# Two sections of 20 and 12 tiles in place of 16 and 16, and the second layer norms on ScalarE behind the last pair

**Trace summary.** How to read it: one execution, slowest core, us unless ns; L and a number is a source line. 1 busy time by engine, 2 the same in 40 slices (tenths; PEclk the granted TensorE clock), 3 DMA queues, 4 the chain that set the end, 5 groups by cost and what they waited for, 6 DMA issues and landing times. The chain is left out here.

```text
span 911.2 us, 17352 instructions
## 1 busy us (share of the span) xinstructions
PE 820.6 (90%) x5220; PEld 456.6 (50%) x5221; DVE 656.3 (72%) x1783; ACT 476.7 (52%) x712; POOL 340.9 (37%) x452
## 2 busy tenths in 40 slices
PE   7969889999999999999999998899798998999800
PEld 4535533434444344434434342488565887888600
DVE  6427889999999999999999994278587222248654
ACT  3423356667656666666666667465422443444402
POOL 3423322111221112111221112374477577777622
PEclk9989989999999999999999999998899999999955
DMA  9785852686547755555424500343124565677573
GB/s 287 208 180 162 164 103 39 117 141 86 102 107 130 141 65 110 110 71 72 54 36 53 71 2 2 111 137 123 47 102 150 165 191 178 185 242 242 191 249 103
DMA packets 90409, 114.59 MB, mean 126 GB/s; under 512 B 9200, under 2 KB 70896, under 8 KB 90352
## 3 DMA queue, kind: packets, MB, share of 16 engines
q1 hardware_dynamic: 75728, 86.79, 44.9%
q0 software_dynamic: 7680, 21.11, 6.3%
q10 hardware_dynamic: 6944, 5.93, 2.0%
HBM read 62.74 MB, written 50.66 MB: 124 GB/s over the span
## 5 line engine op out<-in xcount | busy, mean ns | idle before, releaser
L667 ACT ACTIVATE work<-ps 128x1024 f32<-128x1024 f32 (+3 forms) x384 | 293.8, 809 | 159.9 <-PE ps L734 157.6
L638 POOL TENSOR_SCALAR_AFFINE_SELECT work<-work 128x512 f32<-128x512 f32 x128 | 81.2, 634 | 368.2 <-ACT work L667 368.2
L341 DVE TENSOR_REDUCE m_neg<-ps 128x1 f32<-128x512 f32 (+2 forms) x304 | 195.0, 683 | 10.5 <-PE ps L317 5.7
L337 DVE CUSTOM_DVE_ANT_0 ps<-ps,wgu 128x384 f32<-128x384 f32 (+1 forms) x256 | 154.2, 648 | 16.0 <-PE ps L317 15.5
L317 PE MATMUL ps<-stacks 96*128 96x512 bf16 (+3 forms) x528 | 145.0, 330 | 1.9 <-DVE m_neg L341 1.1
L734 PE MATMUL ps<-stacks 99*128 99x512 bf16 (+3 forms) x528 | 126.6, 329 | 7.4 <-PEq L377 5.3
L749 PE MATMUL ps<-work,vg 128*32 128x512 f32 (+3 forms) x1056 | 110.8, 497 | 0.4 <-POOL work L638 0.2
L1034 POOL DMA_INDIRECT z_back<-stacks,home x96 | 93.1, 970 | 39.3 <-issue 23.5
L317 PEld LDWEIGHTS ps<-stacks 96*128 96x128 bf16 x528 | 49.6, 98 | 93.3 <-DVE m_neg L341 30.9
L1469 PE MATMUL ps<-wgu,work 128*128 x384 | 91.1, 380 | 2.0 <-ACT work L1110 1.9
L1294 DVE TENSOR_TENSOR work<-work,ps 128x256 f32<-128x256 f32 x48 | 20.2, 420 | 92.1 <-ACT work L1116 92.1
(11 more groups left out here) (147 smaller groups left out, 1155.2 us busy)
## 6 DMA issues: line engine op xcount, KB each, us to landing
stacks<-qk_parts SPq DMA_DIRECT2D x132, 128.0 KB, 6.5
y_sorted<-wgu SPq DMA_DIRECT2D x8, 1560.0 KB, 8.0
work<-y_sorted SPq DMA_DIRECT2D x48, 260.0 KB
qk_parts<-work SPq DMA_DIRECT2D x32, 384.0 KB, 2.9
work<-z_back SPq DMA_DIRECT2D x32, 256.0 KB, 4.1
wgu<-qk_parts SPq DMA_DIRECT2D x60, 128.0 KB, 6.4
work<-in_xT SPq DMA_DIRECT2D x8, 512.0 KB, 4.5
work<-in_x SPq DMA_DIRECT2D x8, 512.0 KB, 4.3
```

Of the source, the lines that this page charges most:

```text
L337: dve.tensor_tensor_reduce(out=scores, in0=scores, in1=wide_mask[:, CH - w:], scale=-1.0, scalar=-NEG, op0=ALU.add, op1=ALU.min, accum_out ...
L341: dve.tensor_reduce(dst, ps[:, bank, 0:heads * w].rearrange("p (h k) -> p h k", h=heads), AX.X, ALU.max, negate=True).then_inc(reduced, 1)
L638: pool.affine_select(out=blk_, in_=blk_, compare_op=ALU.is_ge, fill=0.0, base=0, pattern=[[0, GH], [1, P]], channel_multiplier=-1).then_in ...
L667: act.activation(probs[:, s + 2 * pair:s + 2 * pair + 2, off:CH], ps[:, SCORE_BANK + 2 * pair:SCORE_BANK + 2 * pair + 2, off:CH], ACT.Exp, ...
```

**Timings so far.**

| what | before |
|---|---|
| time, median of 3 runs (range) | 915.61 us (914.77 to 919.04) |
| time of the profiled execution | 913.14 us |
| its span in the trace | 911.2 us |
| TensorE busy | 820.6 us (90%) |
| VectorE busy | 656.3 us (72%) |
| ScalarE busy | 476.7 us (52%) |
| GpSimd busy | 340.9 us (37%) |
| mean granted TensorE clock | 0.961 |
| L1034 `send_home`, x96 | 93.1 us busy, 970 ns each |
| L1026 `scatter`, x64 | 62.9 us busy, 983 ns each |
| L1469 gate and up matmuls of the pairs, x384 | 91.1 us busy, from 701.9 to 860.2 us |

**Reference program.**

```python
x = _layernorm(x + attention(x))                  # 16 heads of 16, causal
router_logits = x @ gate_w                        # 256 -> 16 experts
scores = sigmoid(router_logits)
_, selected = top_k(scores + expert_bias, 2)
top_scores = take_along_axis(scores, selected)
top_scores = top_scores / (top_scores.sum(-1) + 1e-20)
shared = silu(x @ shared_gate_w) * (x @ shared_up_w) @ shared_down_w
for e in range(16):                               # comb holds top_scores
    g, u = split(x @ experts_gate_up[e], 2)
    routed += comb[:, e] * (silu(g) * u @ experts_down[e])
x = _layernorm(x + shared + routed)               # the second norm
```

**Patch.** The 8 chunks are split 5 and 3, so section 0 has 20 tiles, 56 blocks and 28 pairs, and section 1 has 12 tiles, 40 blocks and 20 pairs. There are still 48 pairs. Section 0 has 40 y stores; of section 1's 24, 16 (before 12) are sent ahead of the pairs, and 8 stand behind the first four pairs. The places of section 0 are worked out one turn of the chunk loop later. The running count over tiles moves from a scan on VectorE to a chain of accumulating matmuls. The combine of section 0 begins at pair 34 (before 33) with one tile a turn (before four in three turns); tiles 16 to 19 follow behind the last pair without waiting for section 1. All second norms run on ScalarE behind its last pair (before, those of section 0 ran on VectorE beside the pairs), with the deviations on GpSimd behind its last pair; the last chunk's norm and store are done in two halves.

```diff
-SEC_TILES = TILES // SECTIONS
+SPLIT = (5, 3)
+SEC_TILES = [CT * c for c in SPLIT]
...
-            zs = [acc_all[:, SEC_TILES + 2 * r:SEC_TILES + 2 * r + 2, :] for r in range(ZS)]
+            zs = [y_all[:, 2 * r:2 * r + 2, :] for r in range(ZS)]
...
-            LAST_FROM = SEC_PAIRS + 9
-            SENT_BEFORE = 12
+            LAST_FROM = PAIR_AT[1] + 6
+            SENT_BEFORE = 16
+            PARTS = [(c, 0, CT) for c in range(CHUNKS - 1)] + [(CHUNKS - 1, 0, CT // 2), (CHUNKS - 1, CT // 2, CT)]
...
-                    for u in last_tiles(n):
-                        load_z(u)
+                    if LAST_FROM <= n < LAST_FROM + TILE_AT[1]:
+                        load_z(n - LAST_FROM)
...
-                store(0)
-                store(1)
+                for u in range(PAIRS - LAST_FROM, TILE_AT[1]):
+                    load_z(u)
                 z_complete(1)
-                for u in range(SEC_TILES, TILES):
+                for u in range(TILE_AT[1], TILES):
                     load_z(u)
-                    if u in (SEC_TILES + ZSLOTS, SEC_TILES + ZSLOTS + 2):
-                        store(2 + (u - SEC_TILES - ZSLOTS) // 2)
+                for c, low, high in PARTS[-2:]:
+                    sp.wait_ge(normed, CT * c + high)
+                    sp.dma_start(o_v[:, c * CT + low:c * CT + high, :], acc[c][:, low:high, :])\
+                        .then_inc(out_stored[c], 16)
...
                 for n in range(PAIRS):
                     send_home(n)
-                    for i in range(SENT_BEFORE + 2 * n, min(SENT_BEFORE + 2 * n + 2, SCATTERS)):
+                    for i in range(SENT_BEFORE + 2 * n, min(SENT_BEFORE + 2 * n + 2, SCATTERS[1])):
                         scatter(1, i)
-                    c, left = divmod(n - (LAST_FROM + 1), 3)
-                    if 0 <= c < SEC_CHUNKS and left == 0:
-                        second_deviation(c)
-                for c in range(SEC_CHUNKS, CHUNKS):
-                    second_deviation(c, shifted=True)
+                for k in range(len(PARTS)):
+                    second_deviation(k)
...
+                def second_norm(k):
+                    c, low, high = PARTS[k]
+                    act.wait_ge(rstd2_ready, k + 1)
+                    for t in range(low, high):
+                        act.activation(acc[c][:, t, :], acc[c][:, t, :], ACT.Identity,
+                                       scale=rstd2[c][:, t:t + 1], bias=shift2[c][:, t:t + 1]).then_inc(normed, 1)
+
                 staggered(act, [(0, turned), (1, silu), (3, result)], PAIRS, until=2)
...
+                for k, (c, low, high) in enumerate(PARTS):
+                    second_norm(k)
+                    if c < CHUNKS - 1:
+                        act.wait_ge(normed, CT * (c + 1))
+                        act.dma_start(o_v[:, c * CT:(c + 1) * CT, :], acc[c]).then_inc(out_stored[c], 16)
...
-                    link(dve.tensor_copy(run[0], ps[:, COUNT_BANK, SEC_TILES * E:].rearrange("p (t e) -> p t e", e=E)))
-                    at, s = 0, 1
-                    while s < SEC_TILES:
-                        dve.tensor_copy(run[1 - at][:, 0:s, :], run[at][:, 0:s, :]).then_inc(chain, 1)
-                        links[0] += 1
-                        link(dve.tensor_tensor(run[1 - at][:, s:SEC_TILES, :], run[at][:, s:SEC_TILES, :],
-                                               run[at][:, 0:SEC_TILES - s, :], ALU.add))
-                        at, s = 1 - at, 2 * s
-                    assert at == 0
-                    total = run[at][:, SEC_TILES - 1, :]
+                    total = ps[:, COUNT_BANK, SEC_TILES[g] * E:(SEC_TILES[g] + 1) * E]
...
-                for t in range(CHUNKS):
-                    residual(t)
-                    if t == SEC_CHUNKS + 2:
-                        up_to, ends, first_row = expert_ends(0)
-                        rows(0, up_to, first_row)
-                    if t >= 2:
+                for t in range(CHUNKS + 1):
+                    if t < CHUNKS:
+                        residual(t)
+                    if t == CHUNK_AT[1] + 2:
+                        ends, first_row = expert_ends(0)
+                        rows(0, first_row)
+                    if 2 <= t < CHUNKS:
                         route(t - 2)
...
-                for t in range(PAIRS + 2, LAST_FROM + 3 * (SEC_TILES + NORM_BEHIND) // 4 + 1):
-                    last_stage(t)
-                for u in range(SEC_TILES, TILES):
+                for u in range(min(PAIRS + 2 - LAST_FROM, TILE_AT[1]), TILES):
                     combine(u)
...
+                    pe.matmul(ps[:, COUNT_BANK, 0:ends], before_b[:, :], pb, start=True, stop=False)
+                    for t in range(1, SEC_TILES[g] + 1):
+                        mm = pe.matmul(ps[:, COUNT_BANK, t * E:ends], ones_b[:, :], pb[:, 0:ends - t * E],
+                                       start=False, stop=(t == SEC_TILES[g]))
+                    mm.then_inc(counted, 1)
```

More of the change, by code:

```diff
@@ L126, in early_share @@
     return list(range(round(slot * per), round((slot + 1) * per)))
-SECTIONS = 2
 CHUNKS = B * HALVES
-SEC_CHUNKS = CHUNKS // SECTIONS
-SEC_TILES = TILES // SECTIONS
[L134 to L137, removed]
+SPLIT = (5, 3)
+SECTIONS = len(SPLIT)
+SEC_TILES = [CT * c for c in SPLIT]
+SEC_BLOCKS = [t * TOPK + E for t in SEC_TILES]
+SEC_PAIRS = [n // 2 for n in SEC_BLOCKS]
+CHUNK_AT, TILE_AT, BLOCK_AT, PAIR_AT = [[sum(of[:g]) for g in range(SECTIONS + 1)]
+                                        for of in (SPLIT, SEC_TILES, SEC_BLOCKS, SEC_PAIRS)]
+MOST_TILES, MOST_BLOCKS = max(SEC_TILES), max(SEC_BLOCKS)
+PAIRS = PAIR_AT[SECTIONS]
 ROW = D + 4
@@ L140, with fills @@
 TRASHES = 12
-FILLS = SEC_BLOCKS // TRASHES
 ZSLOTS = 8
 ZS = 6
+def fills():
+    parts = []
+    for g in range(SECTIONS):
+        n = 0
+        while n < SEC_BLOCKS[g]:
+            at = (BLOCK_AT[g] + n) % TRASHES
+            size = min(TRASHES - at, SEC_BLOCKS[g] - n)
+            parts.append((g, n, at, size))
+            n += size
+    return parts
+FILLS = fills()
 def wait_count(eng, sem, value):
@@ L203, in build @@
         qk_parts = dram("qk_parts", (2, 3, B * D, N), BF16)
-        y_sorted = [dram(f"y_sorted{g}", (SEC_ROWS, ROW), F32) for g in range(SECTIONS)]
+        y_sorted = [dram(f"y_sorted{g}", (SEC_BLOCKS[g] * P, ROW), F32) for g in range(SECTIONS)]
         z_back = dram("z_back", (TRASH + TRASHES * P, D), F32)
@@ L229, in build @@
         iota_e = sb("iota_e", [P, E], F32)
-        iota_blk = sb("iota_blk", [P, SEC_BLOCKS], F32)
+        iota_blk = sb("iota_blk", [P, MOST_BLOCKS], F32)
         minus_half = sb("minus_half", [P, CT], F32)
@@ L616, in _ @@
                     step(i, i % STACKS)
[L617 to L620, removed]
+                    if i <= len(FILLS):
+                        g, n, at, size = FILLS[i - 1]
+                        sp.dma_start(y_sorted[g][n * P:(n + size) * P, :]
+                                     .rearrange("(b p) d -> p b d", p=P), blank[:, at:at + size, :]).then_inc(blank_stored, 16)
                 step(14, 14 % STACKS, load=False)
                 step(15, 15 % STACKS, more=False)
-                sp.wait_ge(blank_stored, 16 * SECTIONS * FILLS)
+                sp.wait_ge(blank_stored, 16 * len(FILLS))
             @blk.gpsimd
@@ L809, in build @@
         row_of = sb("row_of", [P, TOPK, TILES], U32)
-        block_expert = sb("block_expert", [P, SECTIONS * SEC_BLOCKS], U32)
+        block_expert = sb("block_expert", [P, BLOCK_AT[SECTIONS]], U32)
         with ExitStack() as c3:
@@ L834, in build, with by_tile @@
             gact = [wqk[:, r, :, :].rearrange("p c n -> p (c n)") for r in range(2)]
[L836 to L842, removed]
-            at = 2 * TE
[L844 to L852, removed]
+            TE = MOST_TILES * E
+            def by_tile(words, at, g):
+                return words[:, at:at + SEC_TILES[g] * E].rearrange("p (t e) -> p t e", e=E)
+            picks = small("picks", [P, TOPK * TE])
+            pick = [[by_tile(picks, TE * j, g) for j in range(TOPK)] for g in range(SECTIONS)]
+            at = 2 * TE
+            sorting = small("sorting", [P, at + MOST_BLOCKS + (2 * TOPK + 1) * MOST_TILES])
+            run = [[by_tile(sorting, TE * j, g) for j in range(2)] for g in range(SECTIONS)]
+            over_at = 4096
+            before_at = at
+            at += MOST_BLOCKS
+            row_f, top_s = [[sorting[:, at + k * TOPK * MOST_TILES:at + k * TOPK * MOST_TILES + TOPK * SEC_TILES[g]]
+                             .rearrange("p (j t) -> p j t", j=TOPK) for g in range(SECTIONS)] for k in range(2)]
+            at += 2 * TOPK * MOST_TILES
+            sum_s = [sorting[:, at:at + SEC_TILES[g]] for g in range(SECTIONS)]
             cnt = [bv_all[:, E * j:E * (j + 1)] for j in range(8)]
             cnt_i = [bv_all[:, E * (8 + j):E * (9 + j)].bitcast(I32) for j in range(2)]
-            pick_b = small("pick_b", [P, SEC_TILES, E], BF16)
```

(126 more changed lines are left out.)

36 lines of the change are left out of this document (7 added, 29 removed).

**Outcome.** Faster: a run takes 1.3% less time than it did.

The changed kernel takes 903.37 us (median of 9 runs, 901.84 to 904.44) against 914.36 us of the kernel before (10 runs): a ratio of 0.9871, with a 95% interval from 0.9853 to 0.9890. It is 1.3% faster, by 11 us. The profiled execution took 902.37 us, and its span is 900.6 us against 911.2 us.

A forecast was written before the change was run, and what follows sets the result against it. Three stretches in a row were taken to set the end: GpSimd's y stores, TensorE's pairs, VectorE's combines. 4 - 3 - 1 - 6.3 - 2 = -8.3 us, about 1 us held back, gave 908.5 us, range 903 to 916.

The forecast's parts named there:

- The start: Ahead of the first pair: 40 stores, the last issued near 699 us, bring the first pair to 706 us, +4 us.
- places that come behind the last chunk's residual: Section 0's places come some 7 us later, pairs begin near 713 us, about 921 us; slower by over 0.5%: 0.12.
- The pairs: Pairs on TensorE: fewer stores between results, -3 us, and fewer loads and no norms beside the last pairs, -1 us.
- The 3 us for GpSimd's stores between results: Pairs carrying two y stores each: ten filled the six result buffers, four fit into them, -3 us.
- The 1 us for lighter last pairs: Last pairs: fewer loads and no norms beside them, another -1 us.
- The combines: VectorE's tail: four tiles fewer behind the last results, tiles 16 to 19 in its idle time, -6.3 us.
- The last chunk's halves: End of the tail: last norm shrinks from four tiles to two, -1 us, its store halves, about -1 us.
- What was held back for the places: Places of section 0: about 1 us of the -8.3 us sum held back for them.

**Why the prediction missed the size.**

The forecast was 908.5 us, from a sum of -8.3 us of which 1 us was held back, against the 915.61 us then known of the kernel before. The direction held; the measured gain is 11.0 us, against 914.36 us. The forecast summed five terms.

**The start, forecast +4 us, measured +1.0: the step that failed.** The forecast let the 40 stores of section 0 begin where the 32 had begun, at 648.93 us, as long as the places were ready as early as before, and so put the first pair at 706 us. They began at 643.35 us, and the first pair's matmuls at 702.84 us. What it had wrong is what released the first store. In the kernel before that was not the places, which were written by 640.52 us, but GpSimd's last deviation of the first norm, which stands ahead of the stores in its program. Its row on GpSimd's timeline of the kernel before:

```profile
646.22 0.23 POOL L1005 TENSOR_SCALAR rstd<-moments 128x4 f32<-128x4 f32 x1 [11.75 <-DVE moments L1168]
```

It waited 11.75 us for the last chunk's residual and its moments, and these stood behind 8.2 us of counting on VectorE. The change puts the counting behind that residual, and the count itself takes 5.1 us (637.23 to 642.36) in place of 8.2. So the places came 1.8 us later and the stores 5.6 us earlier. The forecast had named places that come behind the last chunk's residual, some 7 us later, as what would make the kernel slower, about 921 us. They do come behind it, and that order is what moved the stores forward. With that order alone, in the kernel before, the first pair moved from 701.87 to 695.71 us and the time fell from 914.02 to 907.84 us. With the lighter counting, sections of 16 and 16 tiles and the old order the first pair came at 698.76 us.

That the stores would now set the start was right: TensorE waits 13.6 us for the first rows. Forecast were about 3 us for a store to land and 3 for the row load; the rows show 2.47 and 4.40. The Trainium skill, page "DMA: Bandwidth & Descriptors", section "Anatomy of one DMA — SWDGE (gpsimd) path", gives a GpSimd DMA 2.0 us plus its bytes at 436 bytes per ns; for the 133 KB of a store that is an estimate of 2.3 us, and the trace's 2.47 us agrees.

**The pairs, forecast -4 us, measured -5.1.** The 3 us for GpSimd's stores between results were about right: in the kernel before ScalarE waited 11.5 us for free result buffers, in the changed one not at all, and with 20 in place of 12 stores ahead in the kernel before, the pairs took 2.6 us less and the time fell by 3.4 us. The 1 us for lighter last pairs was too small: the kernel before lost 2.6 us over its last ten steps, the changed one none. With the old pace of loads and combines put back there, 1.95 us returned in the trace, and the time rose by 2.3 us, part of which is a start 1.4 us later that this does not explain.

**The combines, forecast -6.3 us, measured -6.3.** Tiles 16 to 19 fit into VectorE's idle time, which fell from 10.72 to 3.37 us.

**The last chunk's halves, forecast -2 us, measured -0.3.** ScalarE's norm did fall from 2.07 to 1.09 us and the wait for the last store got shorter, but the end of the block took 1.7 us more. With the chunk in one piece, 11.2 us passed from the last combine to the end, with halves 10.8.

**What was held back for the places, +1 us, was not needed.** They were written by 642.36 us, and the stores started at 643.35 us.

**The main cause of the measured outcome** is work taken out of the pairs' way, in two halves of like size, and not the shorter tail by itself. The pairs lost 5.1 us of disturbance: with more stores sent ahead alone they took 2.6 us less, and with the old pace of loads put back they lost 1.95 us again. And the counting left the path ahead of the pairs, by its later place and by the scan that it lost, which ended the shared expert 11.0 us earlier (689.29 in place of 700.31 us); the split spends this on eight more stores, so the first pair moves by only +1.0 us, and collects it as four fewer combines, -6.3 us. That the split by itself brings nothing beyond the noise was shown by time: with even sections and the same order, the kernel takes 903.79 us against 903.37. Its trace shows where the gain sits then, a start 5.8 us earlier and combines 6.3 us longer, though a lower clock had delayed that start. The single effects don't add up: with even sections and the old order the kernel still took only 905.01 us, so the order, worth 6.2 us in the kernel before, was worth about 1.2 us beside the lighter counting, a difference whose intervals overlap. No run changed the counting alone, so how much of the 11.0 us is the order and how much the lighter counting stays open.

**What to carry to other kernels.**

When a change moves a block of work within one engine's program, look at what stands behind it there: the 8.2 us of counting cost nothing for their own result and everything for the residual behind them, and through it another engine's first store. Price a shorter tail together with what feeds it, since here 6.3 us at the end had to be bought with 5.8 us of stores at the start. In the kernel before GpSimd fell behind by 1.81 us a pair (5.06 us of issue in steps of 3.25), and no pair lost more than 0.1 us by it before the 21st, when ScalarE's wait for a free buffer had grown to 4.3 us; so count the steps against the buffers.

**What the runs showed of the hardware that was not expected.**

TensorE's clock differs behind the last chunk's residual. Rows of TensorE's timeline in the kernel before (idle time and releaser in brackets):

```profile
650.39 1.09 PE L1406 MATMUL ps<-ident,v_home 128*128 128x128 f32 x8 [2.54 <-ACT v_home L1089]
654.75 3.78 PE L1433 MATMUL ps<-stacks,wsg 128*128 128x512 f32 x4 [3.26 <-ACT stacks L1094]
```

and of the same matmuls in the changed kernel:

```profile
646.25 1.98 PE L1420 MATMUL ps<-stacks,wsg 128*128 128x512 f32 x4 [1.38 <-ACT stacks L1096]
648.07 1.88 PE L1420 MATMUL ps<-stacks,wsu 128*128 128x512 f32 x4
```

After waits of 2.54 and 3.26 us four matmuls took 3.78 us, at a granted clock of 0.64 from 655 to 660 us, the lower level for most of it; after one wait of 1.38 us they took 1.98, at a granted clock of 1.00, the upper level, from 647 to 660. So about 1.8 us of the earlier end of the shared expert is clock. The Trainium skill, page "TensorE: Matmul & The Clock Gate", section "Part 1: The HAM clock gate (the "warmup" mystery)", names two levels, 1.2 and 2.4 GHz; the factor of 2.0 between 3.78 and 1.88 us agrees. The earlier residual by itself does not keep the clock up. With the counting moved behind it in the kernel before, and nothing else changed, the two waits became one of 4.67 us, and the matmuls were slow all the same:

```profile
648.78 3.60 PE L1433 MATMUL ps<-stacks,wsg 128*128 128x512 f32 x4 [4.67 <-ACT stacks L1094]
```

With even sections and the changed kernel's order they took 3.78 us behind a wait of only 1.58 us. Why the clock fell there and not behind the 1.38 us is not shown. The changed kernel pays at its start: behind the 13.6 us of waiting the granted clock was 0.66 from 702.8 to 706 us, the lower level for most of it, and the first pair's matmuls took 2.96 us in place of 1.89.

SyncE's wait at the end of the last block, 3.8 to 4.1 us in the four traces with one last store and 5.5 to 5.9 us in the four with two, was not expected either and stays unexplained.
